# Routing's small products moved from the shared PSUM bank into the transposes' bank, and queries made in two halves

### What is the reference?

```python
h = jnp.concatenate([tokens(x), txt], axis=1)            # (4, 577, 128)
q = (x @ Wq).reshape(b, s, H, K)                          # x = layernorm(h); H = 8, K = 64
k = (x @ Wk).reshape(b, s, H, K)
v = (x @ Wv).reshape(b, s, H, D)                          # D = 128
scores = jnp.einsum('bqhk,bshk->hbqs', q, k) / np.sqrt(K)
scores = jnp.where(scores == 0, -1e9, scores)
att = jax.nn.softmax(scores, axis=-1)
o = jnp.einsum('hbqs,bshd->bqhd', att, v).reshape(b, s, H * D) @ Wo + bo
h = h + layernorm(o + x) * gamma + beta
...
logits = layernorm(h) @ Ws + bs                           # 8 experts
probs = softmax(logits); prob_max = max(probs); routes = argmax(probs)
y_e = gelu(xt @ W1[e] + b1[e]) @ W2[e] + b2[e]            # for each expert e
h = h + y_{routes} * prob_max
```

### Which lines change?

The turn, the router's product and the ranks no longer use bank Q. They get columns behind the turned probabilities in PT's second bank and a list of their own, `misc`, with its own two semaphores. TensorE makes them in a step just before the turn of the probabilities, after ScalarE's last copy out of PT; ScalarE copies all three out (VectorE copied the ranks and read the logits from PSUM before). The turn goes from h = 2 to h = 3, and the ranks from h = 7 to h = 0 of the next row; what follows from them on VectorE and GpSimd moves by one step or more. The queries of a tile are made as two halves of four heads, at h = 0 and h = 2, in matmuls, copies, subtractions and exchanges of half the size. Keys go from h = 3 and 6 to h = 4 and 6, and the values' steps from (0, 5), ..., (4, 1), (4, 3), (4, 5) to (0, 5), (0, 7), ..., (4, 1), (4, 5), as (j, h). The diff is cut to its core.

```diff
-    aux = [("q", 0), ("v", 0, 2 * NX)]
-    V_STEPS = [(0, 5)] + [(j, h) for j in range(1, NX) for h in (1, 5)] + [(NX, 1), (NX, 3), (NX, 5)]
+    aux = [("q", 0, 0), ("q", 0, 1), ("v", 0, 2 * NX)]
+    V_STEPS = [(0, 5), (0, 7)] + [(j, h) for j in range(1, NX) for h in (1, 5)] + [(NX, 1), (NX, 5)]
     AUX_AT = {}
+    misc = []
+    MISC_AT = {}
     for m in range(STEPS):
         row, h = divmod(m, H)
         b, j = divmod(row, NT)
         now = []
         if m == 0:
             now.append(("v", 0, 2 * NX + 1))
-        if h == 0 and row + 1 < TILES:
-            now.append(("q", row + 1))
-        if h == 2 and row >= 2:
-            now.append(("turn", row - 2))
-        if h == 4 and row >= 2:
-            now.append(("route", row - 2))
-        if h == 7 and row >= 2:
-            now.append(("rank", row - 2))
-        if b + 1 < B and j < NX and h in (3, 6):
-            now.append(("k", b + 1, j, h // 6))
+        if h in (0, 2) and row + 1 < TILES:
+            now.append(("q", row + 1, h // 2))
+        if b + 1 < B and j < NX and h in (4, 6):
+            now.append(("k", b + 1, j, h // 5))
         if b + 1 < B and (j, h) in V_STEPS:
             now.append(("v", b + 1, V_STEPS.index((j, h))))
         AUX_AT[m] = now
         aux += now
+        now = []
+        if h == 0 and row >= 3:
+            now.append(("rank", row - 3))
+        if h == 3 and row >= 2:
+            now.append(("turn", row - 2))
+        if h == 4 and row >= 2:
+            now.append(("route", row - 2))
+        MISC_AT[m] = now
+        misc += now
     aux += [("b1",)]
+    misc += [("rank", TILES - 3)]
     for T in (TILES - 2, TILES - 1):
-        aux += [("turn", T), ("route", T), ("rank", T)]
+        misc += [("turn", T), ("route", T), ("rank", T)]
     AUX = {use: n for n, use in enumerate(aux)}
-    assert H // 2 == NX and len(AUX) == len(aux)
+    MISC = {use: n for n, use in enumerate(misc)}
...
-        LG = P
+        LG = (NT + 1) * P
...
-            def queries_hi(r):
-
-                act.wait_ge(aux_filled, AUX["q", r] + 1)
+            def queries_hi(r, part):
+
+                act.wait_ge(aux_filled, AUX["q", r, part] + 1)
                 if r >= 2:
                     act.wait_ge(scored, (r - 1) * H)
-                    act.wait_ge(q_crossed, 32 * (r - 1))
+                    act.wait_ge(q_crossed[part], 32 * (r - 1))
                 for par in range(2):
-                    nc.scalar.activation(QS[0:K, r % 2, par::2, :],
-                                         Q[par * K:par * K + K, :].rearrange("p (i m) -> p i m", m=P), ACT.Copy)\
+                    nc.scalar.activation(QS[0:K, r % 2, 4 * part + par:4 * part + 4:2, :],
+                                         Q[par * K:par * K + K, 0:2 * P].rearrange("p (i m) -> p i m", m=P), ACT.Copy)\
                         .then_inc(q_hi, 1)
...
+            def keep_logits(T):
+
+                act.wait_ge(misc_filled, MISC["route", T] + 1)
+                if T >= 1:
+                    act.wait_ge(lg_negated, T)
+                nc.scalar.activation(logits[:, :], PTf[:, LG:LG + E], ACT.Copy).then_inc(misc_taken, 1)
+
+            def keep_ranks(T):
+
+                act.wait_ge(misc_filled, MISC["rank", T] + 1)
+                if T >= 1:
+                    act.wait_ge(counted, T)
+                nc.scalar.activation(ranks[:, :], PTf[:, RK:RK + 2 * E], ACT.Copy).then_inc(misc_taken, 1)
...
                 if m >= LAG:
+                    act.wait_ge(p_turned, m - LAG + 1)
+                    for use in MISC_AT.get(m, ()):
+                        if use[0] == "turn":
+                            keep_turned(use[1])
+                        if use[0] == "route":
+                            keep_logits(use[1])
+                        if use[0] == "rank":
+                            keep_ranks(use[1])
                     evacuate(m - LAG)
...
+            keep_ranks(TILES - 3)
             for T in (TILES - 2, TILES - 1):
                 keep_turned(T)
+                keep_logits(T)
                 sum_logits(T)
+                keep_ranks(T)
...
-            def cross_queries(r):
-
-                pool.wait_ge(q_lo, r + 1)
-                pool.wait_ge(aux_taken, AUX["q", r] + 1)
+            def cross_queries(r, part):
+
+                pool.wait_ge(q_lo, 2 * r + part + 1)
+                pool.wait_ge(aux_taken, AUX["q", r, part] + 1)
                 if r >= 2:
                     pool.wait_ge(scored, (r - 1) * H)
-                pool.dma_start(QX[0:K, r % 2, :, :], QS[K:2 * K, r % 2, :, :]).then_inc(q_crossed, 16)
-                pool.dma_start(QX[K:2 * K, r % 2, :, :], QS[0:K, r % 2, :, :]).then_inc(q_crossed, 16)
-
-            cross_queries(0)
...
-                if h == 1 and row + 1 < TILES:
-                    cross_queries(row + 1)
+                if h in (1, 3) and row + 1 < TILES:
+                    cross_queries(row + 1, h // 2)
                 if h == 2 and row >= 3:
...
                 dve.wait_ge(rstd3_done, T * 2 + 2)
                 if T >= 1:
-                    dve.wait_ge(aux_filled, AUX["turn", T - 1] + 1)
+                    dve.wait_ge(misc_filled, MISC["turn", T - 1] + 1)
                 nc.vector.tensor_scalar(x3[:, :], h_row[:, T, 0:D], stat3[:, 0:1], stat3[:, 1:2],
                                         ALU.subtract, ALU.mult).then_inc(x3_done, 1)
 
             def negate_logits(T):
 
-                dve.wait_ge(aux_filled, AUX["route", T] + 1)
+                dve.wait_ge(misc_taken, MISC["route", T] + 1)
+                if T >= 1:
+                    dve.wait_ge(lg_summed, T)
                 settle_vec()
-                nc.vector.tensor_tensor_reduce(neg_lg[:, :], Q[:, LG:LG + E], bsS[:, :], -1.0, 3e38,
-                                               ALU.add, ALU.min, neg_max[:, 0:1]).then_inc(aux_taken, 1)
...
+                nc.vector.tensor_tensor_reduce(neg_lg[:, :], logits[:, :], bsS[:, :], -1.0, 3e38,
+                                               ALU.add, ALU.min, neg_max[:, 0:1]).then_inc(lg_negated, 1)
...
-            def evacuate_ranks(T):
-                dve.wait_ge(aux_filled, AUX["rank", T] + 1)
-                nc.vector.tensor_copy(ranks[:, :], Q[:, RK:RK + 2 * E]).then_inc(aux_taken, 1)
-
-
             def places_by_expert(T):
-                dve.wait_ge(aux_taken, AUX["rank", T] + 1)
+                dve.wait_ge(misc_taken, MISC["rank", T] + 1)
...
-            def queries_lo(r):
+            def queries_lo(r, part):
 
                 for par in range(2):
-                    dve.wait_ge(q_hi, 2 * r + par + 1)
-                    nc.vector.tensor_tensor(QS[K:2 * K, r % 2, par::2, :],
-                                            Q[par * K:par * K + K, :].rearrange("p (i m) -> p i m", m=P),
-                                            QS[0:K, r % 2, par::2, :].bitcast(F32), ALU.subtract)\
+                    heads = slice(4 * part + par, 4 * part + 4, 2)
+                    dve.wait_ge(q_hi, 4 * r + 2 * part + par + 1)
+                    nc.vector.tensor_tensor(QS[K:2 * K, r % 2, heads, :],
+                                            Q[par * K:par * K + K, 0:2 * P].rearrange("p (i m) -> p i m", m=P),
+                                            QS[0:K, r % 2, heads, :].bitcast(F32), ALU.subtract)\
                         .then_inc((q_lo, aux_taken)[par], 1)
...
+                if row >= 3 and h == 1:
+                    places_by_expert(row - 3)
                 if row >= 2:
                     if h == 0:
                         mean_and_variance(row - 2, 1)
-                    if h == 5:
+                    if h == 6:
                         mark_largest(row - 2)
-                    if h == 6:
+                    if h == 7:
                         choose_expert(row - 2)
-                if row >= 3 and h == 0:
-                    places_by_expert(row - 3)
...
-                    if h == 4:
+                    if h == 5:
                         negate_logits(row - 2)
-                    if h == 5:
+                    if h == 6:
                         highest_order(row - 2)
-                    if h == 7:
-                        evacuate_ranks(row - 2)
...
+            def misc_bank(*use):
+
+                if MISC[use] > 0:
+                    pe.wait_ge(misc_taken, MISC[use])
+
             def turn_tile(T):
 
                 pe.wait_ge(x3_done, T + 1)
-                to = aux_bank("turn", T)
-                nc.tensor.transpose(to[:, 0:P], x3[:, :], ident[:, :]).then_inc(aux_filled, 1)
+                misc_bank("turn", T)
+                nc.tensor.transpose(PTf[:, NT * P:(NT + 1) * P], x3[:, :], ident[:, :]).then_inc(misc_filled, 1)
 
             def route_tile(T):
 
-                to = aux_bank("route", T)
-                nc.tensor.matmul(to[:, LG:LG + E], x3T[:, :], WsS[:, :], start=True, stop=True).then_inc(aux_filled, 1)
+                misc_bank("route", T)
```

(135 more changed lines are left out.)

### Where does the old version spend its time?

One profiled execution on the slowest core, in us unless ns is written; L12 is line 12 of the kernel. 1 busy time (PEld: TensorE's weight loads), 2 busy tenths in 40 slices (PEclk: granted clock), 3 DMA queues, 4 the chain that ended last, 5 costly groups with the idle time before them and its releaser, 6 DMA issues.

```text
span 648.5 us, 13269 instructions
## 1 busy us (share of the span) xinstructions
PE 553.6 (85%) x4058; PEld 504.2 (78%) x4059; DVE 442.8 (68%) x1317; ACT 371.8 (57%) x812; POOL 262.4 (40%) x457
## 2 busy tenths in 40 slices
PE   3896779998899898898998898999899899179891
PEld 3894368898798798797988798888899899168781
DVE  0426777867777777777777777777878786646661
ACT  3105266676666676676676676666666675135550
POOL 3104033344454454443454443444455455424432
PEclk9558899999999999999999999999999999669996
DMA  9800199911011011011011011011911100041000
GB/s 251 170 0 0 33 229 233 240 34 34 6 38 34 6 37 34 3 38 27 12 39 33 6 37 26 13 38 39 293 38 36 34 6 6 11 96 38 19 24 5
DMA packets 38428, 37.19 MB, mean 57 GB/s; under 512 B 3093, under 2 KB 32511, under 8 KB 38236
## 3 DMA queue, kind: packets, MB, share of 16 engines
q1 hardware_dynamic: 30748, 21.59, 13.8%
q0 software_dynamic: 4928, 13.50, 8.6%
q10 hardware_dynamic: 2688, 1.32, 0.9%
HBM read 12.90 MB, written 13.60 MB: 41 GB/s over the span
## 4 chain that ended last, share of the span: by engine, by line
PE 45%; issue 23%; DVE 19%; DMA 4%; POOL 3%; SPq 2%; DVEq 2%; ACT 1%; ACTq 0%; POOLq 0%
PE O L1224 15%; PE SL L1200 8%; PE PT L1211 6%; PE Q L1184 5%; DVE score L893 4%; PE Q L1170 3%; DMA h_row<-in_txt_dram 3%; DVE QS L863 2%; PE Q L1163 2%; PE SL L1306 2%; DVE rden L877 1%; DVE zero_mark L884 1%; PE O L1316 1%; SPq L307 1%; SPq L308 1%
## 5 line engine op out<-in xcount | busy, mean ns | idle before, releaser
L644 POOL TENSOR_SCALAR pn<-prob,rden 128x577 f32<-128x577 f32 x160 | 120.1, 751 | 251.1 <-DVE rden L877 186.1
L884 DVE TENSOR_SCALAR zero_mark<-SL 128x577 f32<-128x577 f32 x160 | 121.4, 758 | 86.9 <-PE SL L1200 84.6
L457 ACT ACTIVATE prob<-score,rmax 128x577 f32<-128x577 f32 x160 | 124.2, 776 | 91.3 <-DVE rmax L893 91.1
L893 DVE CUSTOM_DVE_ANT_0 score<-SL,zero_mark 128x577 f32<-128x577 f32 x160 | 121.2, 757 | 13.3 <-DVE zero_mark L884 12.3
L464 ACT ACTIVATE pT<-PT 128x640 f32<-128x640 f32 x160 | 112.5, 703 | 23.1 <-PE PT L1211 18.2
L1211 PE MATMUL PT<-ident,pn 128*128 128x128 f32 (+1 forms) x800 | 113.4, 273 | 2.2 <-ACT pT L464 2.2
L1211 PEld LDWEIGHTS PT<-ident,pn 128*128 128x128 f32 (+1 forms) x800 | 95.2, 140 | 18.4 <-issue 16.4
L1224 PE MATMUL O<-stage,pT 128*128 128x128 f32 (+1 forms) x800 | 103.7, 277 | 0.6 <-DVE y_row L757 0.5
L1224 PE MATMUL O<-V,pT 128*128 128x128 f32 (+1 forms) x800 | 103.8, 277 | 0.1
L1224 PEld LDWEIGHTS O<-stage,pT 128*128 128x128 f32 (+1 forms) x800 | 95.6, 192 | 1.2 <-issue 0.7
L1224 PEld LDWEIGHTS O<-V,pT 128*128 128x128 f32 (+1 forms) x800 | 95.6, 192 | 0.3
(11 more groups left out here) (176 smaller groups left out, 868.6 us busy)
## 6 DMA issues: line engine op xcount, KB each, us to landing
QX<-QS POOLq DMA_DIRECT2D x40, 256.0 KB, 3.6
rows_by_expert<-blank SPq DMA_DIRECT2D x8, 660.0 KB, 7.0
rows_by_expert<-blank SPq DMA_DIRECT2D x8, 594.0 KB, 7.2
stage<-in_x_dram SPq DMA_DIRECT2D x12, 196.0 KB
stage<-in_L_ffn_W_dram SPq DMA_DIRECT2D x1, 2048.0 KB, 9.3
stage<-in_L_tok_W_dram SPq DMA_DIRECT2D x1, 1176.0 KB, 6.0
V<-rows_by_expert SPq DMA_DIRECT2D x17, 66.0 KB, 2.2
h_row<-in_txt_dram ACTq DMA_DIRECT2D x4, 256.0 KB, 13.4
```

What stands on the lines that cost most here:

```text
L457: nc.scalar.activation(prob[:, g % 2, :], score[:, g % 2, :], ACT.Exp, bias=rmax[:, g % 2:g % 2 + 1], scale=-1.0, accum_out=den[:, g % 2:g ...
L644: nc.gpsimd.tensor_scalar(pn[:, m % 2, 0:S], prob[:, m % 2, :], rden[:, m % 2:m % 2 + 1], 1.0, ALU.mult, ALU.mult).then_inc(p_normed, 1)
L884: nc.vector.tensor_scalar(zero_mark[:, :], slots[g % 2][:, AT:AT + S], 0.0, -1e9 * K ** 0.5, ALU.is_equal, ALU.mult).then_inc(z_done, 1)
L893: nc.vector.tensor_tensor_reduce(score[:, g % 2, :], slots[g % 2][:, AT:AT + S], zero_mark[:, :], -(K ** -0.5), 3e38, ALU.add, ALU.min, rm ...
```

### What were the times without the change?

| what | before |
|---|---|
| median of 3 runs | 651.11 us |
| profiled execution, its span | 650.1 us, 648.5 us |
| PE busy | 553.6 us (85%) |
| DVE busy | 442.8 us (68%) |
| ACT busy | 371.8 us (57%) |
| POOL busy | 262.4 us (40%) |
| PE busy from 110 to 300 us | 175.45 of 190.00 us |
| PE busy from 300 to 490 us | 176.50 of 190.00 us |
| DVE busy in the same two stretches | 143.12 and 145.26 us |

### What happened to the run time?

| | before | after |
|---|---|---|
| median | 651.15 us (650.48 to 651.45, 4 runs) | 624.12 us (623.09 to 624.62, 4 runs) |
| profiled execution, its span | 650.1 us, 648.5 us | 624.1 us, 622.5 us |
| PE busy from 110 to 300 us | 175.45 us | 180.23 us |
| PE busy from 300 to 490 us | 176.50 us | 184.49 us |
| DVE busy in the same two stretches | 143.12, 145.26 us | 152.42, 161.72 us |

A forecast was written before the change was run, and what follows sets the result against it. The prediction took TensorE to set attention's pace, about 93% busy, its idle time nearly all waits for bank Q's copies. Its terms, -16.5 - 7 + 10.5 + 3.5 = -9.5 us, gave 641.6 us, stated as 642, between 636 and 650.

The forecast's parts named there:

- The waits for the ranks' copy, for x and for the keys, 16.5 us, vanish.: Attention: queries' 8.2 us wait for the ranks' copy, turn's 7.3 for x3, ranks' 1 for keys' low parts all vanish.
- Halving the queries saves 7 us at the values.: Values at h = 1: half the low parts' work cuts 12 waits from 1.1 to about 0.5 us, saving 7 us.
- The lost pause at the ranks, with which the prediction reckoned: VectorE loses the pause the ranks' stall gave it, holding each value wait at h = 1 to about 0.5 us.
- the way to the other side which the prediction named: VectorE falls behind, halving gains nothing, 27 value waits of 1.1 us (29.7 against 13.1): 654.7 us; chance of slower 0.13.
- Keys and values in neighbouring steps cost 10.5 us.: Keys at h = 4 before values at h = 5, 6 before 7: 15 pairs, 0.7 us each, 10.5 us.
- The end of attention is 3.5 us longer.: After TensorE's last step VectorE waits for the last whole rank's copy before making x: 3.5 us more.

### Why was the prediction wrong in size?

The cause of the gain was named rightly, and the sum was too small: 9.5 us against 27. **The main cause is that routing's three products no longer stand in the one bank between queries, keys and values.** With that alone (own bank, ScalarE's copies and the later steps, but whole queries) the kernel took 622.85 us, 0.9573 of the time before (0.9552 to 0.9593), against 0.9593 (0.9577 to 0.9610) for the whole change. The same steps and copies without the bank took 737.81 us, since the ranks and the turn then waited in the shared bank for the queries and keys of their new steps.

Term by term:

- **"The waits for the ranks' copy, for x and for the keys, 16.5 us, vanish."** This is the step that failed: they did vanish, but they were worth far more. Measured from the scores of one step to those of the next, over rows 1 to 19 of the attention's 20 rows, the ranks and the queries behind them had cost 17.0 us and the turn 9.0 us; with the bank alone 0.2 us of these 26 is left. The prediction took the idle time of the matmuls. A matmul's end is modelled in the profile, and the next one needs its weights first, so each stall looks shorter there than it is: one turn's wait had 1.22 us as a matmul, 1.45 us as a weight load, and 1.44 us were missing in its step. The Trainium skill's Perfetto Trace Analysis states in its section Tensor Engine Instruction that the reported end is an estimate, computed from the instruction's size. This case agrees in so far as that wait, counted from the modelled end, is 0.22 us shorter than what its step lost. This term alone is 9 of the 17 us that the sum fell short.
- **The router's product was not in the sum.** It cost no matmul wait of its own kind, but its weights waited 3.1 us for the keys' low parts, and h = 4 lost 6.7 us in all. The bank alone took this to 5.4 us, since the values of the same step then waited for y_row, the sum that VectorE makes behind the keys' low parts; with the whole change, whose keys come a step later, VectorE makes y_row first, and 0.1 us is left. So moving the keys from h = 3 to 4 brought some 5 us that the prediction did not see; no kernel moved the keys alone, but rows without keys at h = 3 had no such wait.
- **"Halving the queries saves 7 us at the values."** That wait fell from 16.3 to 12.8 us, 3.5 us, of which the bank alone brought 1.5. The prediction took the low parts to start with the end of the scores and to need 0.7 us for half the data. They took 0.88 us instead of 1.41, and they start when VectorE has ended its maximum: in 8 of the 12 rows that was 0.66 us after the next scores began, against 0.37 before, so the wait in these steps fell by 0.25 us only (1.36 to 1.11). The lost pause at the ranks, with which the prediction reckoned, is not the reason: with the bank alone, where that pause is gone too, the maximum ended 0.20 to 0.22 us after the next scores began in ten of the 12 rows. The lag came with the halves and what moved with them. Its 0.46 us are about the 0.45 us of the half that TensorE no longer makes ahead of a row's first scores; that this is the reason is not shown. It is the way to the other side which the prediction named (1.1 us for every wait of the values): 8 of the 12 old waits did stay at 1.1 us, the new ones were 0.7 to 0.9 us.
- **"Keys and values in neighbouring steps cost 10.5 us."** They cost 9.9 us in rows 1 to 19 (8.2 at h = 5 and 1.7 at h = 7), so this term was nearly right.
- **"The end of attention is 3.5 us longer."** From the end of attention to the turn of the first expert tile it took 1.8 us longer; by the end of the last DMA instruction 1.3 us were left of it.
- **Three terms were not in the sum.** The first step's scores come 2.6 us later, because the second half of the first queries waits in the shared bank for the low parts of the first (its matmuls waited 8.14 us). Row 0 is 2.1 us longer, 0.85 us of it a product of values that moved there. The clock has a part in it: granted from 76 to 102 us, which is mostly row 0, it was 1.00 before and 0.93 after. With queries in halves and routing still in the shared bank, which leaves TensorE the same work there, it was 1.00 and row 0 took 26.47 us instead of 26.84; and with nothing changed but the exchanges counted on two semaphores it was 0.87, and row 0 took 26.35 us against 24.78. And the end, from the last DMA instruction to the end of the program, fell from 9.27 to 4.57 us, since GpSimd's last DRAIN took 3.02 us instead of 7.75. This comes with the halved DMAs: the kernel before with nothing changed but its exchange cut into 80 DMAs took 645.20 us, 0.9936 of the time before (0.9915 to 0.9957), with a DRAIN of 2.85 us.

So the halves as a whole were worth nothing: beside the kernel with the bank alone they cost 3.1 us at the start and 2.2 us in rows 1 to 19 (411.5 and 413.8 us), and gave 4.7 us back at the end, for spans of 622.1 and 622.5 us. Not tried was the bank with every product at its old step, so the shares of bank and step are known for the turn only: put back to h = 2 in the changed kernel it lost 2.0 us there, and the kernel took 625.67 us.

### What carries over to other kernels?

Where many small products go through one bank in turn, each waits for the copy of the one before, and moving the small ones to unused columns of a bank whose rhythm is fixed anyway can be worth much more than making the large ones smaller. Price such waits from the interval between two fixed points of the loop, or from the weight loads' idle time, and not from the matmuls'. After every wait that goes, ask which one lay behind it: here a wait for y_row stood behind the router's.

### What did the hardware show that was not expected?

- The program ended with a DRAIN of GpSimd, and how long it took depended on GpSimd's DMAs more than 100 us earlier: 2.85 to 3.02 us in four kernels with 80 exchanges of queries of 128 KB, and 7.75 us in four with 40 of 256 KB. The count on their semaphore has no part in it (7.75 us with the count split on two). In the kernel before, the last DMA packet in the trace had ended at 640.0 us and the DRAIN began at 640.5 us, so it did not wait for a transfer that the trace shows. Whether the number or the size of the DMAs decides, and why, is open.
- With matmuls waiting 2 to 3.4 us in most rows, the granted clock of attention went from 1.00 (its 2.4 GHz level throughout) to means of 0.90 to 0.93, so that TensorE was at the 1.2 GHz level for part of the time: the kernel with queries in halves and routing still in the shared bank, which took 745.16 us, had 0.92 from 110 to 490 us. The Trainium skill's TensorE: Matmul & The Clock Gate says under "What's actually happening" that "the default state is throttled, and activity releases the throttle". The traces agree in this much: stalls up to 1.5 us, as before the change, left the clock at 1.00 from 110 to 490 us.
- Where it was not stalled, the loop was steady to a few hundredths of a microsecond: a bare step took 2.20 us before and after, and each thing put between cost the same in every row from 1 to 19.
